# A GNN kernel's opening: fewer seven-product groups in the first pair of column chunks, their x differences formed later

## What was changed

The first pair has 2 quads instead of 5, behind 14 plain items of its first chunk, and 28 plain items in all; the other pairs keep theirs. Groups 11 to 13 are thus plain in the first pair and quads later. Their x is loaded a first time in its natural parts, and again at the items 20, 22 and 24, where the differences for the later quads are formed. The x ring has 4 slots. The weights are loaded behind item 9 into the buffer of h, and split by ScalarE and VectorE at item 13; the bias row is loaded behind item 18 and split at item 25. The normalisation is cut into four steps instead of three, set at other items; the second branch of the last chunk follows the first at a shorter distance in its first items (`LAST_LAGS`).

```diff
--- before.py
+++ after.py
...
-XRING = 3
+XRING = 4
...
-LAST_LAGS = [0, 1, 2, 3, 3, 3, 3, 3, 4, 5, 6]
-
-FIRST_ORDER = ([("u", 0, g) for g in range(10)]
-               + [("q", None, 0), ("u", 0, 10), ("q", None, 1), ("u", 1, 0), ("q", None, 2), ("q", None, 3),
-                  ("u", 1, 1), ("q", None, 4)]
-               + [("u", 1, g) for g in range(2, UNITS)])
+LAST_LAGS = [0, 0, 0, 0, 0, 1, 2, 3, 4, 5, 6]
+
+PLAIN = GROUPS - 2
+FIRST_ORDER = ([("u", 0, g) for g in range(PLAIN)]
+               + [("q", None, 3), ("u", 1, 11), ("q", None, 4), ("u", 1, 12), ("u", 1, 13)]
+               + [("u", 1, g) for g in range(UNITS)])
 ORDER = ([("u", 0, g) for g in range(6)]
          + [("q", None, 0), ("u", 0, 6), ("q", None, 1), ("u", 0, 7), ("q", None, 2), ("u", 0, 8), ("u", 0, 9),
             ("q", None, 3), ("q", None, 4), ("u", 0, 10)]
          + [("u", 1, g) for g in range(UNITS)])
-PER = len(ORDER)
 ITEMS = [(p,) + item for p in range(PAIRS) for item in (FIRST_ORDER if p == 0 else ORDER)]
-LATE = [2 if p == 0 else 0 for p in range(PAIRS)]
-FINAL = PAIRS * PER - UNITS
-X_AT = {0: [0], 1: [1], 2: [2], 3: [3, UNITS], 4: [4], 5: [5, UNITS + 1], 6: [6, UNITS + 2], 7: [7],
-        8: [8, UNITS + 3], 9: [9, UNITS + 4], 11: [10]}
-X_ORDER = [g for k in sorted(X_AT) for g in X_AT[k]]
+START = [0] + [len(FIRST_ORDER) + p * len(ORDER) for p in range(PAIRS)]
+LATE = [1 if p == 0 else 0 for p in range(PAIRS)]
+FINAL = len(ITEMS) - UNITS
+
+PLAIN_X, QUAD_X, TURN_X = range(3)
+X_AT = {k: [(PLAIN_X, k)] for k in range(PLAIN)}
+X_AT[8].append((QUAD_X, 14))
+X_AT[10].append((QUAD_X, 15))
+X_AT.update({20 + 2 * q: [(TURN_X, UNITS + q)] for q in range(3)})
+X_ORDER = [x for k in sorted(X_AT) for x in X_AT[k]]
+X_ROUNDED = []
+for k in sorted(X_AT):
+    X_ROUNDED += [(x, 0) for x in X_AT[k] if x[0] != TURN_X]
+    X_ROUNDED += [(x, 1) for x in X_AT[k] if x[0] != PLAIN_X]
...
-        w_in = sums[:, 0:NW * D].rearrange("p (k d) -> p k d", k=NW)
+        small = h_w[:, NW * D:WCOLS]
+        w_in = h_w[:, 0:NW * D].rearrange("p (k d) -> p k d", k=NW)
...
-        turn_x = later[:, 0, :].rearrange("p (k d) -> p k d", k=4)
+        turn_x = normed[:, :].rearrange("p (k d) -> p k d", k=4)
...
-                r = ((2 * p + half) * UNITS + g) * P
+                if g < UNITS:
+                    src, r = adj_units, ((2 * p + half) * UNITS + g) * P
+                else:
+                    src, r = adj_quads, ((p * QUADS + g - UNITS) * 2 + half) * P
...
-                if n == 3:
-                    sp.dma_start(sums[:, 0:WCOLS], wts).then_inc(w_loaded, 16)
+                if n == 9:
+                    sp.dma_start(h_w[:, :], wts).then_inc(w_loaded, 16)
+                if n == 18:
...
-            pool.wait_ge(w_loaded, 16)
-            nc.gpsimd.tensor_copy(small[:, :], sums[:, NW * D:WCOLS]).then_inc(small_ready, 1)
-            pool.wait_ge(row_loaded, 16)
-            nc.gpsimd.tensor_copy(rows_w[:, :], row_in).then_inc(rows_w_ready, 1)
-            pool.wait_ge(rows_w_ready, 1)
-            nc.gpsimd.tensor_tensor(rows_w[LOW:PAIR, :], merged_y[LOW:PAIR, 0:ROW], rows_w[LOW:PAIR, :].bitcast(F32),
-                                    ALU.subtract).then_inc(rows_w_ready, 1)
-            pool.wait_ge(rows_w_ready, 2)
-            pool.wait_ge(w_scaled, 2)
-            nc.gpsimd.tensor_copy(w_hi[:, :, :], w_in).then_inc(w_hi_ready, 1)
-            pool.wait_ge(w_hi_ready, 1)
-            nc.gpsimd.tensor_tensor(w_lo[:, :, :], w_in, w_hi[:, :, :].bitcast(F32),
-                                    ALU.subtract).then_inc(w_lo_ready, 1)
...
-                    xh, xl = x_hi[:, g, 2 * b + u, :], x_lo[:, g, 2 * b + u, :]
+                    if g < UNITS:
+                        xh, xl = x_hi[:, g, 2 * b + u, :], x_lo[:, g, 2 * b + u, :]
+                    else:
+                        tile = (0, 1)[u] if b == 0 else (2, 3)[u]
+                        xh, xl = q_hi[:, g - UNITS, tile, :], q_lo[:, g - UNITS, tile, :]
                     ah, al = a_hi[:, at + u, :], a_lo[:, at + u, :]
...
                     pe.wait_ge(ident_ready, 1)
-                    pe.wait_ge(rows_w_ready, 2)
+                if n == START[1]:
+                    pe.wait_ge(rows_w_ready, 1)
                     pe.wait_ge(ones_ready, 1)
...
+                if kind == QUAD_X:
+                    nc.scalar.copy(q_hi[:, g - UNITS, 0:3, :], src[:, 0:3, :]).then_inc(x_hi_ready, 1)
+                elif g < UNITS:
                     nc.scalar.copy(x_hi[:, g, :, :], src).then_inc(x_hi_ready, 1)
                 else:
-                    q = g - UNITS
-                    nc.scalar.copy(q_hi[:, q, 0:3, :], src[:, 0:3, :]).then_inc(x_hi_ready, 1)
-                    act.wait_ge(turn_x_ready, 3 * (q + 1))
-                    nc.scalar.copy(q_hi[:, q, 3:QB, :], turn_x).then_inc(x_hi_ready, 1)
+                    nc.scalar.copy(q_hi[:, g - UNITS, 0:4, :], src).then_inc(x_hi_ready, 1)
+
+            def turned_x_high(i):
+
+                kind, g = X_ORDER[i]
+                if kind == TURN_X:
+                    act.wait_ge(used, AT[ITEMS.index((0, "u", 1, g))].used)
+                act.wait_ge(turn_x_ready, 3 * turned_before(i) + 3)
+                nc.scalar.copy(q_hi[:, g - UNITS, 3:QB, :], turn_x).then_inc(x_hi_ready, 1)
...
+                    if n == 13:
+                        act.wait_ge(w_scaled, 2)
+                        nc.scalar.copy(w_hi[:, :, :], w_in).then_inc(w_hi_ready, 1)
+                    if n == 25:
+                        act.wait_ge(row_loaded, 16)
+                        nc.scalar.copy(rows_w[:, :], row_in).then_inc(rows_hi_ready, 1)
...
+                if X_ORDER[i][0] == QUAD_X:
+                    x_low(i)
...
-                if n == first_quad:
-                    dve.wait_ge(w_lo_ready, 1)
-                elif q == 0:
+                if n > first_item(p, "q", None):
+                    dve.wait_ge(a_lo_ready, AT[previous_quad(n)].pieces + 3)
+                elif p:
                     dve.wait_ge(c_ready[1], 2 * p - 1)
-                else:
...
-                if 28 <= s <= 30:
-                    norm_step(m, s - 28)
+                if s == 28:
+                    norm_step(m, 0)
+                    norm_step(m, 1)
+                if s == 29:
+                    norm_step(m, 2)
+                if s == 30:
+                    norm_step(m, 3)
...
+                if n == 12:
+                    dve.wait_ge(w_loaded, 16)
...
+                    if n == 13:
+                        dve.wait_ge(w_hi_ready, 1)
+                        nc.vector.tensor_tensor(w_lo[:, :, :], w_in, w_hi[:, :, :].bitcast(F32),
+                                                ALU.subtract).then_inc(w_lo_ready, 1)
+                    if n == 25:
+                        dve.wait_ge(rows_hi_ready, 1)
+                        nc.vector.tensor_tensor(rows_w[LOW:PAIR, :], merged_y[LOW:PAIR, 0:ROW],
+                                                rows_w[LOW:PAIR, :].bitcast(F32),
+                                                ALU.subtract).then_inc(rows_w_ready, 1)
...
```

More of the change, by code:

```diff
@@ L103, with turned_before, first_item @@
 AT = places()
+def turned_before(i):
+    return sum(kind != PLAIN_X for kind, _ in X_ORDER[:i])
 def last_item(p, kind, half):
     return max(n for n, it in enumerate(ITEMS) if it[:3] == (p, kind, half))
+def first_item(p, kind, half):
+    return min(n for n, it in enumerate(ITEMS) if it[:3] == (p, kind, half))
 def previous_quad(n):
@@ L159, in build @@
         w_lo = sb("w_lo", [P, NW, D], F32R)
-        small = sb("small", [P, SMALL])
         rows_w = sb("rows_w", [PAIR, ROW], F32R)
@@ L166, in build @@
         zeros = sb("zeros", [P, COLS], F32R)
-        h = sb("h", [P, 2, COLS])
+        h_w = sb("h_w", [P, WCOLS])
         h_hi = sb("h_hi", [P, 2, COLS], F32R)
@@ L179, in build @@
         normed = sb("normed", [P, COLS])
-        w_in = sums[:, 0:NW * D].rearrange("p (k d) -> p k d", k=NW)
+        h = h_w[:, 0:2 * COLS].rearrange("p (b c) -> p b c", b=2)
+        small = h_w[:, NW * D:WCOLS]
+        w_in = h_w[:, 0:NW * D].rearrange("p (k d) -> p k d", k=NW)
         row_in = merged_y[0:PAIR, 0:ROW]
@@ L224, in build @@
         x_lo_ready = sem("x_lo_ready")
-        small_ready = sem("small_ready")
         w_scaled = sem("w_scaled")
@@ L228, in build @@
         w_lo_ready = sem("w_lo_ready")
+        rows_hi_ready = sem("rows_hi_ready")
         rows_w_ready = sem("rows_w_ready")
@@ L298, in load_unit @@
                     for u, loaded in ((0, first_loaded[n]), (1, a_loaded[load % LOADS])):
-                        sp.dma_start(raw(load)[:, u, :],
-                                     adj_units[r:r + P, u * COLS:(u + 1) * COLS]).then_inc(loaded, 16)
+                        sp.dma_start(raw(load)[:, u, :], src[r:r + P, u * COLS:(u + 1) * COLS]).then_inc(loaded, 16)
                 else:
                     sp.dma_start(raw(load).rearrange("p u c -> p (u c)"),
```

(136 more changed lines are left out.)

## What the kernel has to compute

```python
# x, x2: 4096x128   adj: 4096x4096   L = 3   D = 128, all float32
def conv(x, a, eps, W, b):
    ax = a @ x
    h = ax + (1.0 + eps[0]) * ax
    for i in range(L):
        h = relu(h @ W[i].T + b[i])
    return h
merged = concatenate((conv(x, adj, eps1, W1, b1), conv(x2, adj, eps2, W2, b2)), axis=1)
out = layernorm(x + merged @ Wm.T + bm, axis=-1)
```

## Baseline

| | us |
|---|---|
| median of 3 runs | 422.41 (422.15 to 423.39) |
| profiled execution | 421.9 |
| its span | 420.2 |
| TensorE busy | 400.8 (95%) |
| VectorE busy | 346.3 (82%) |
| ScalarE busy | 244.3 (58%) |
| GpSimd busy | 12.0 (3%) |

### One profiled run, no edit

The page is one execution under the profiler, slowest core; times in us unless marked ns, Lnnn a source line. Parts: engine busy times, 40 slices in busy tenths (PEclk is TensorE's granted clock), DMA queues, the critical chain, the costliest instruction groups (busy, mean ns, idle before and its releaser), DMA issues.

```text
span 420.2 us, 4848 instructions
## 1 busy us (share of the span) xinstructions
PE 400.8 (95%) x1739; PEld 322.1 (77%) x1739; DVE 346.3 (82%) x518; ACT 244.3 (58%) x324; POOL 12.0 (3%) x20
## 2 busy tenths in 40 slices
PE   8786998999999999999999999999999999999994
PEld 6464776878888888788888888788888888767784
DVE  5789999796689899795599799796589899797376
ACT  6553755566677666466468566466557575476332
POOL 0204000000000000000000000000000000000000
PEclk9989899999999999999999999999999999999998
DMA  8877454657354555575445454566445545474010
GB/s 270 295 258 256 188 200 154 246 176 251 115 184 162 179 197 195 181 230 210 150 155 193 153 195 165 193 232 216 151 160 182 210 150 201 150 245 157 0 50 26
DMA packets 23559, 76.50 MB, mean 182 GB/s; under 512 B 2672, under 2 KB 2928, under 8 KB 23536
## 3 DMA queue, kind: packets, MB, share of 16 engines
q1 hardware_dynamic: 22976, 74.37, 52.1%
q0 software_dynamic: 560, 1.84, 1.3%
HBM read 74.09 MB, written 2.10 MB: 181 GB/s over the span
## 4 chain that ended last, share of the span: by engine, by line
PE 76%; DVE 14%; DMA 4%; issue 3%; ACT 2%; SPq 1%; DVEq 0%; ACTq 0%
PE acc L387 18%; PE acc L388 18%; PE acc L389 17%; PE z L387 4%; PE z L388 4%; PE z L389 4%; DVE a_lo L797 3%; DMA x_in<-xs 3%; PE z L453 2%; PE z L455 2%; PE z L454 2%; DMA a_in<-adj_quads 2%; DVE x_lo L765 2%; ACT a_hi L635 1%; DVE sums L815 1%
## 5 line engine op out<-in xcount | busy, mean ns | idle before, releaser
L387 PE MATMUL acc<-a_hi,x_hi 128*128 128x512 f32 x344 | 137.5, 400 | 10.2 <-DVE a_lo L797 9.7
L388 PE MATMUL acc<-a_hi,x_lo 128*128 128x512 f32 x344 | 135.5, 394 | 0.0
L389 PE MATMUL acc<-a_lo,x_hi 128*128 128x512 f32 x344 | 135.3, 393 | 0.0
L797 DVE TENSOR_TENSOR a_lo<-a_in,a_hi 128x1024 fp32r<-128x1024 f32 x84 | 102.0, 1218 | 13.4 <-ACT a_hi L635 13.4
L387 PEld LDWEIGHTS acc<-a_hi,x_hi 128*128 128x128 f32 x344 | 65.3, 190 | 29.0 <-DVE a_lo L797 15.5
L635 ACT CAST a_hi<-a_in 128x1024 fp32r<-128x1024 f32 x84 | 86.6, 1047 | 0.7 <-DMA a_in<-adj_units 0.7
L389 PEld LDWEIGHTS acc<-a_lo,x_hi 128*128 128x128 f32 x344 | 65.2, 189 | 14.4
L388 PEld LDWEIGHTS acc<-a_hi,x_lo 128*128 128x128 f32 x344 | 65.3, 190 | 13.6
L652 ACT CAST a_hi<-sums 128x1024 fp32r<-128x1024 f32 x40 | 42.1, 1053 | 49.8 <-DVE sums L828 34.4
L875 DVE TENSOR_TENSOR h_lo<-h,h_hi 128x512 fp32r<-128x512 f32 x60 | 41.2, 687 | 27.7 <-ACT h_hi L668 27.5
L834 DVE TENSOR_TENSOR a_lo<-sums,a_hi 128x1024 fp32r<-128x1024 f32 x40 | 48.3, 1221 | 0.0
(11 more groups left out here) (130 smaller groups left out, 456.2 us busy)
## 6 DMA issues: line engine op xcount, KB each, us to landing
a_in<-adj_units SPq DMA_DIRECT2D x84, 512.0 KB, 3.5
a_in<-adj_quads SPq DMA_DIRECT2D x40, 512.0 KB, 3.5
x_in<-xs SPq DMA_DIRECT2D x16, 256.0 KB, 3.5
a_in<-adj_units SPq DMA_DIRECT2D x8, 256.0 KB, 5.0
rest<-x_rest SPq DMA_DIRECT2D x8, 256.0 KB, 3.9
out<-normed POOLq DMA_DIRECT2D x7, 256.0 KB, 2.4
sums<-wts SPq DMA_DIRECT2D x1, 516.5 KB, 6.8
out<-normed SPq DMA_DIRECT2D x2, 128.0 KB, 1.8
```

What stands on the lines that cost most here:

```text
L387: nc.tensor.matmul(bank, xh, ah, start=start, stop=False)
L388: nc.tensor.matmul(bank, xl, ah, start=False, stop=False)
L389: return nc.tensor.matmul(bank, xh, al, start=False, stop=stop)
L797: nc.vector.tensor_tensor(blocks(a_lo, it.at[0], 2), raw(it.load), blocks(a_hi, it.at[0], 2).bitcast(F32), ALU.subtract).then_inc(a_lo_rea ...
```

## Forecast, written ahead of the run

TensorE was taken to bound most of the span, VectorE the opening; 16.5 us lost there, less 6.5 staying lost and 2.0 for added matmuls, gave 8 us off: 414.5 us, range 411.5 to 418.5.

## On the chip

Change in run time: -4.2%.

The changed kernel took 404.79 us (median of 4 runs, 404.49 to 405.26) against 422.39 us for the kernel before in the same comparison: a ratio of 0.958, 95% interval 0.9562 to 0.9598, 17.6 us less. The forecast was 414.5 us, so the direction was right and the size less than half of what came.

What follows compares the result with a forecast made beforehand.

Steps and rivals of the forecast that it cites:

- The main cause: Opening, 8 to 80 us: VectorE is the full engine, busy 66.96 of 72 us; the change takes about 13 us off it.
- What the opening could give: From 8 to 80 us, 245 matmuls need 55.5 us, so 16.5 us are lost; added matmuls cost 2.0 us.
- the x differences of the three groups: First pair: VectorE's x differences for three groups move behind 80 us, out of the opening.
- what would stay lost: Opening: 6.5 us stay lost to first landings, extra x pieces and the two quads.
- The transfers were taken to be close behind TensorE: Opening's plain items: 786 KB take 2.4 us at 323 GB/s, against 2.72 us of TensorE, which becomes the limit.
- the rest stays as it was: Other pairs and the end: they stay as they were, nothing gained there.
- the shorter lags: Last chunk: the shorter lags are worth nothing that shows.
- The strongest way to be slower: From 8 to 80 us transfers give 226 GB/s, 0.8 us lost on each of 14 items: about 424 us; slower 0.05.
- What GpSimd's split costs: Opening: while GpSimd splits the weights, VectorE's small operations stretch, the 128x256 difference to a mean of 856 ns.

## Looking back

### Why the prediction was right in direction and too small

**The main cause was named, and shown.** The kernel before lost time in its opening mainly because VectorE had too much to do for each matmul: 66.96 us for 245 matmuls from 8 to 80 us, 0.273 us each, where TensorE needs 0.2266. In the changed kernel it is 64.90 us for 312, 0.208 us each, and TensorE runs at nearly its own pace. With five quads put back into the changed kernel it took 412.2 us (7.9 us more span, although nine matmuls are saved), with 271 matmuls in that stretch at 0.246 us of VectorE each. With two quads kept and 18 us of useless VectorE additions put into the opening it took 419.5 us (14.7 us more span), with 252 matmuls at 0.274 us. So more work on VectorE is enough to bring the loss back, whatever the order. The real quads are the largest single part of the gain, 7.9 of 17.4 us of span, and not all of it.

**What the opening could give was right.** The forecast counted 16.5 us lost from 8 to 80 us before, at 0.2266 us a matmul, and 2.0 us for nine matmuls more. Both hold: 1748 matmuls for 1739, and a stretch that now runs at nearly that pace. One reading did not hold: the x differences of the three groups were to move behind 80 us, and they run at 64, 69 and 75 us.

**The step that failed: what would stay lost.** It was put at 6.5 us, for first landings, extra x pieces and the two quads, as an estimate without a row behind it. Measured by the same count it is 72 - 312 x 0.2266 = 1.3 us, so this one term was 5.2 us too high, and the opening gave 16.5 - 1.3 - 2.0 = 13.2 us by 80 us instead of 8 (14.1 us at a matmul somewhat later). TensorE's waits over that stretch come to 0.6 us, so first landings, extra x pieces and quads together cost it next to nothing. The forecast did not split its 6.5 us, so how much each of the three was too high cannot be told. Three things that it did not see bear on it:

- The transfers were taken to be close behind TensorE, by 323 GB/s, the highest of the rows read, from 10 to 20 us. That was no limit of theirs: the changed kernel moved 404 GB/s over the same stretch, and the kernel before itself 393 GB/s just ahead of it. Nor were the DMA engines idle, at a share of 0.97. In that stretch the weights and the bias row were loaded. With only these loads put back to their early place the changed kernel moved 322 GB/s from 12 to 16 us where it had moved 407, at nearly the same DMA share. At 404 GB/s 786 KB land in 1.9 us, well under the 2.72 us of TensorE. The Trainium skill, "DMA: Bandwidth & Descriptors", section Specifications, gives about 358 GB/s as the limit of HBM for one core and 435 GB/s as that of the fabric. This trace lies above the first and below the second, and the measurement decides.
- The weights' load was not priced apart, only GpSimd's split. It stood ahead of the x piece of the fifth item, which landed 6.9 us after its issue in the kernel before. With only that load moved back to its early place the changed kernel lost 2.7 us of span; with GpSimd's split as well, 3.7 us.
- Part of the loss was time at the lower clock, and it went with the waits. Before, 15 matmuls ran at a granted clock of 0.50 (1.2 GHz), 0.43 us apart instead of 0.23: 3.0 us, in two stretches, one behind a wait of 3.25 us and one behind a wait of 4.08 us. The changed kernel has none before its last matmul.

The windows behind the first of these (the last two numbers are DMA share and GB/s), first of the kernel before, then of that run, then of the changed kernel:

```profile
8.00:10.00 2.00, 2.00 (x11) 1.64 (x10) 1.80 (x4) 1.83 (x4) 0.00 (x0) 1.00 1.05 393
```

```profile
12.00:16.00 4.00, 4.00 (x19) 3.32 (x18) 1.84 (x3) 1.31 (x3) 0.00 (x0) 1.00 1.03 322
```

```profile
12.00:16.00 4.00, 4.00 (x20) 3.30 (x19) 2.99 (x5) 3.02 (x5) 0.00 (x0) 1.00 1.04 407
```

**The second step that failed: the rest stays as it was.** The forecast said that the other pairs and the end do not move and the shorter lags are worth nothing that shows. The end gave 2.5 us and the middle pairs 0.9. With the old lags alone the changed kernel took 406.4 us, 1.7 us more span. Before, TensorE was busy for 23.53 of 25 us from 360 to 385 us, after for all of 25 us in the like stretch: the forecast had put these 1.5 us of idle time at nothing, without a row. The 2.5 and 0.9 us, the 5.2 us above and 0.9 us more between 80 and 99 us make up, to rounding, the 9.4 us by which 8 fell short of the span's 17.4.

**The strongest way to be slower did not come.** It let the transfers stay at the 226 GB/s of 8 to 80 us. They moved 285 GB/s over the same stretch, and 404 at their best: a mean rate at a DMA share of 0.65 did not say what the queue can give. The requests came earlier; the x piece of the fifth item was asked for at 6.5 us instead of 10.6.

**What GpSimd's split costs was rightly seen, but it is small in the new order.** In the kernel before a 128x256 difference on VectorE took 2.61 us, beside GpSimd's 128x1024 subtraction (start, duration):

```profile
33.80 2.61 DVE L772 TENSOR_TENSOR later<-x_in 128x256 f32<-128x256 f32 x1
```

```profile
33.41 2.71 POOL L373 TENSOR_TENSOR w_lo<-sums,w_hi 128x1024 fp32r<-128x1024 f32 x1
```

It ends 0.3 us after GpSimd does; without GpSimd the same operation takes 0.42 us. The Trainium skill, "SBUF — State Buffer", section Who interferes with whom, says that "a DVE instruction with two SBUF inputs contends with a GpSimd instruction that reads SBUF" (DVE is VectorE). The trace agrees, with 2.61 for 0.42 us. In the changed kernel with the split back on GpSimd a difference was stretched to 2.66 us too, and TensorE did not wait for it.

**What stays open.** By spans, the parts put back one at a time cost 7.9 (quads), 3.7 (weights) and 1.7 us (lags), 13.3 of 17.4. The rest is the x ring of four, the normalisation's new places and what the parts do to each other; with weights, ring and lags put back together 7.6 us were lost, 2.2 more than weights and lags alone (1.4 by the ratios to the kernel before on the same chip). Neither the ring nor the normalisation was tried alone.

### What to carry to other kernels

Count, for the stretch that loses time, the work of each helper engine for one matmul, and compare it with the matmul's own pace; an arithmetic saving on the full engine (7 products for 8) is a loss where the helper that prepares it is the limit. When such a limit is taken away, price what stays lost from rows: a transfer rate seen in one window is a lower bound, even where the DMA share is near 1, as other loads may be in it, and half-clock time went with the waits here. Keep loads that are needed late out of the queue ahead of loads that the first items wait for.

### What was not expected

The transfers moved 404 GB/s from 10 to 20 us with loads of 256 and 512 KB, where the kernel before had shown 323. The additions on VectorE cost nearly all of their own time (14.7 of 18 us), although TensorE had hardly waited in the changed kernel: no wait in the trace does not mean slack behind it. And with the weights' load early, a wait of TensorE of 2.1 us near 19 us was followed by a stretch at half clock in the run with GpSimd's split, while one of 1.5 us at the same item, in the run without that split, was not.
